# First attention of a two-layer transformer kernel: half-query units, two shared PSUM rings, two-bank maxima, 32-row score products

### Which function is being tuned?

```python
q = (X @ Wq).reshape(B, S, 32, 8).transpose(0, 2, 1, 3)      # B=1, S=1024, 32 heads of width 8
k = (X @ Wk).reshape(B, S, 8, 8).transpose(0, 2, 1, 3)       # 8 key/value heads
v = (X @ Wv).reshape(B, S, 8, 8).transpose(0, 2, 1, 3)
k, v = jnp.repeat(k, 4, axis=1), jnp.repeat(v, 4, axis=1)    # 4 query heads share one
scores = jnp.einsum('bhqd,bhkd->bhqk', q, k) / np.sqrt(8)
weights = jax.nn.softmax(scores, axis=-1)
out = jnp.einsum('bhqk,bhkd->bhqd', weights, v)
```

### What was edited?

The unit of work becomes half the queries of one group (16 units of 8 steps). The maxima of a unit are 16 pairs of products, each filling two banks and read by one VectorE instruction; 20 pairs run before the first step (all of unit 0 and 4 of unit 1), then two a step. Scores are made straight from `krep` and `qb`, each head in its own 32 rows, in three lots a step, one of them of two heads. Two rings of PSUM banks are shared: banks 0-1 and 2 by scores and query spreading, 3-4 and 5-6 by maxima and turning; bank 7 keeps the values' sum. `vg`, the copy of the values, is gone, and all loops are unrolled.

```diff
-    MAX_BANKS, PVB, TRB = (4, 5), 6, 7
-    FIRST_BANKS = (5, 4, PVB)
+    UNITS, STEPS = KV_HEADS * NH, NJ
+    PAIRS = GQ * NJ // NH
+    LEAD = 4
+    SLOTS, LAG = 4, 2
+    SCORE_BANKS, MAX_BANKS, PVB = (0, 2), (3, 5), 7
+    QA_STEP, QB_STEP, TURN_STEP = 4, 7, 3
...
+                s_heads[u, kt] = ((0, 1), (2,), (3,)) if len(s_place) % 2 == 0 else ((0,), (1, 2), (3,))
...
-                for q in range(4):
-                    cols = slice(half * HALF + q * P, half * HALF + (q + 1) * P)
-                    nc.tensor.matmul(ps[:, TRB, q * P:(q + 1) * P], repq_r[:, par, :], qT[:, pair, cols],
-                                     start=True, stop=False)
-                    last = nc.tensor.matmul(ps[:, TRB, q * P:(q + 1) * P], m4[:, half * 4 + q, :], id_r[:],
-                                            start=False, stop=True)
+                nc.tensor.matmul(ps[:, bank, :], repq_r[:, g % 2, :], qT[:, g // 2, qh * HALF:(qh + 1) * HALF],
+                                 start=True, stop=False)
                 for q in range(4):
+                    last = nc.tensor.matmul(ps[:, bank, q * P:(q + 1) * P], m4[:, u % 2, q, :], id_r[:],
+                                            start=False, stop=(q == 3))
...
+            def max_pair(x):
...
+                bank = m_bank(x)
+                for half in range(NH):
+                    last = nc.tensor.matmul(ps[:, bank + half, :], qa[:, u % 2, j * P:(j + 1) * P],
+                                            kk[g % 2][:, h, half * HALF:(half + 1) * HALF], start=True, stop=True)
+                last.then_inc(max_full, 1)
+            def scores(u, kt, heads):
+                bank = s_bank((u, kt, heads[0]))
+                if kt == 0 and heads[0] == 0:
+                    pe.wait_ge(score_free, s_place["qb", u][0] + 1)
+                for i, h in enumerate(heads):
+                    rows = slice(h * QUAD, (h + 1) * QUAD)
+                    last = nc.tensor.matmul(ps[:, bank + i, :], krep[rows, group_of(u)[0], kt * P:(kt + 1) * P],
+                                            qb[rows, u % 2, :], start=True, stop=True)
+                last.then_inc(score_full, 1)
...
+            for x in range(PAIRS + LEAD):
+                max_pair(x)
+            spread_q_max(0)
+            for u in range(UNITS):
+                for kt in range(STEPS):
...
+                    if kt == QA_STEP and u + 2 < UNITS:
+                        spread_q(u + 2)
+                    if pairs:
+                        max_pair(pairs[0])
+                    if kt == TURN_STEP and u:
+                        turn(u - 1)
+                    if kt == QB_STEP and u + 1 < UNITS:
+                        spread_q_max(u + 1)
+                    scores(u, kt, heads[0])
+                    values(step - LAG, 0)
+                    scores(u, kt, heads[1])
+                    if pairs[1:]:
+                        max_pair(pairs[1])
+                    values(step - LAG, 1)
+                    scores(u, kt, heads[2])
...
+                    for heads in step_heads(u, kt):
+                        n, slot, _ = s_place[u, kt, heads[0]]
+                        bank = SCORE_BANKS[slot]
+                        act.wait_ge(score_full, n + 1)
+                        nc.scalar.activation(probs[:, step % SLOTS, heads[0]:heads[-1] + 1, :],
+                                             ps[:, bank:bank + len(heads), :], ACT.Exp, scale=SCALE)\
+                            .then_inc(score_free, 1)
+                    if kt == LAG - 1 and u:
+                        values_out(u - 1)
...
-                nc.vector.tensor_reduce(mxp[:, j, h, half:half + 1], ps[:, banks[n % len(banks)], :], AX.X, ALU.max)\
-                    .then_inc(max_done, 1)
+                nc.vector.tensor_reduce(nm[:, u % 2, j, h:h + 1], ps[:, bank:bank + 2, :], AX.XY, ALU.max, negate=True)\
+                    .then_inc(max_free, 1)
```

More of the change, by code:

```diff
@@ L512, in attention0_core @@
[L512 to L516, removed]
-        block = ctx.enter_context(nc.Block())
[L519 to L545, removed]
@@ L547, in pair_of @@
-        def pair_of(g, par, pair1):
-            return LASTG // 2 if is_last(g) else (pair1 if par == 0 else pair1 - 1)
+        nm = chip.sb("ac_nm", [P, 2, 4, GQ], ctx=ctx)
+        m4 = chip.sb("ac_m4", [P, 2, 4, P], F32R, ctx)
+        rinv = chip.sb("ac_ri", [P, 2, 4, GQ], ctx=ctx)
+        (score_full, score_free, max_full, max_free, m_ready, pv_mm, o_out, zeroed, order_sem) = (
+            chip.sem("ac_" + s) for s in ("sful", "sfre", "mful", "mfre", "mrdy", "pv", "out", "zero", "ord"))
@@ new lines, in attention0_core, with group_of, max_pairs, s_take @@
+        m4q = m4[:].rearrange("p u q (h r) -> p u q h r", h=GQ)
+        block = ctx.enter_context(nc.Block())
+        def group_of(u):
+            return u // NH, u % NH
+        def max_pairs(step):
+            first = PAIRS + LEAD + 2 * step
+            return [x for x in (first, first + 1) if x < UNITS * PAIRS]
+        s_place, s_heads = {}, {}
+        s_last = [0, 0]
+        def s_take(key):
+            n = len(s_place)
+            s_place[key] = n, n % 2, s_last[n % 2]
+            s_last[n % 2] = n + 1
@@ new lines, in attention0_core @@
+        s_take(("qa", 0))
+        s_take(("qa", 1))
+        s_take(("qb", 0))
+        for u in range(UNITS):
+            for kt in range(STEPS):
+                if kt == QA_STEP and u + 2 < UNITS:
+                    s_take(("qa", u + 2))
+                if kt == QB_STEP and u + 1 < UNITS:
+                    s_take(("qb", u + 1))
+                s_heads[u, kt] = ((0, 1), (2,), (3,)) if len(s_place) % 2 == 0 else ((0,), (1, 2), (3,))
+                for heads in s_heads[u, kt]:
+                    s_take((u, kt, heads[0]))
@@ new lines, in attention0_core @@
+        m_place = {}
+        for x in range(PAIRS + LEAD):
+            m_place[x] = len(m_place)
+        for u in range(UNITS):
+            for kt in range(STEPS):
+                for i, x in enumerate(max_pairs(u * STEPS + kt) or (None,)):
+                    if x is not None:
+                        m_place[x] = len(m_place)
+                    if i == 0 and kt == TURN_STEP and u:
+                        m_place["turn", u - 1] = len(m_place)
+        m_place["turn", UNITS - 1] = len(m_place)
@@ L551, in _, with step_heads, exps_done @@
+        def step_heads(u, kt):
+            return s_heads[u, kt]
+        def exps_done(u, kt):
+            return s_place[u, kt, step_heads(u, kt)[-1][0]][0] + 1
         @block.tensor
         def _(pe):
[L553 to L557, removed]
@@ L574, in turn, with s_bank @@
-            def turn(g, qh):
-                pe.wait_ge(o_out, g * NH + (qh + 1))
-                for q in range(4):
[L578 to L582, removed]
-                if part == 0:
[L586 to L592, removed]
+            def s_bank(key):
+                n, slot, before = s_place[key]
+                if before:
+                    pe.wait_ge(score_free, before)
+                return SCORE_BANKS[slot]
@@ new lines, in m_bank, with spread_q, spread_q_max @@
+            def m_bank(key):
+                n = m_place[key]
+                if n >= 2:
+                    pe.wait_ge(max_free, n - 1)
+                return MAX_BANKS[n % 2]
+            def spread_q(u):
+                g, qh = group_of(u)
+                nc.tensor.matmul(ps[:, s_bank(("qa", u)), :], repq_r[:, g % 2, :],
+                                 qT[:, g // 2, qh * HALF:(qh + 1) * HALF], start=True, stop=True)\
+                    .then_inc(score_full, 1)
+            def spread_q_max(u):
+                g, qh = group_of(u)
+                bank = s_bank(("qb", u))
+                pe.wait_ge(m_ready, u + 1)
+                nc.tensor.matmul(ps[:, bank, :], repq_r[:, g % 2, :], qT[:, g // 2, qh * HALF:(qh + 1) * HALF],
+                                 start=True, stop=False)
+                for q in range(4):
+                    last = nc.tensor.matmul(ps[:, bank, q * P:(q + 1) * P], m4[:, u % 2, q, :], id_r[:],
+                                            start=False, stop=(q == 3))
+                last.then_inc(score_full, 1)
@@ new lines, in max_pair @@
+            def max_pair(x):
+                u, p = divmod(x, PAIRS)
+                g, qh = group_of(u)
+                j, h = divmod(p, GQ)
+                if p == 0:
+                    pe.wait_ge(score_free, s_place["qa", u][0] + 1)
+                if qh == 0 and j == 0:
+                    pe.wait_ge(att.kk_done, g * GQ + h + 1)
+                bank = m_bank(x)
[3 more added lines that the diff above has]
+                last.then_inc(max_full, 1)
@@ L593, in values @@
+            def values(step, part):
+                if step < 0:
+                    return
+                u, kt = divmod(step, STEPS)
+                if part == 0:
+                    pe.wait_ge(score_free, exps_done(u, kt))
+                    if kt == 0 and u:
```

(241 more changed lines are left out.)

39 lines of the change are left out of this document (2 added, 37 removed).

### What does the profiler show before the change?

The page is one execution under the profiler, slowest core; times in us unless marked ns, Lnnn a source line. Parts: engine busy times, 40 slices in busy tenths (PEclk is TensorE's granted clock), DMA queues, the critical chain, the costliest instruction groups (busy, mean ns, idle before and its releaser), DMA issues. The chain is left out here.

```text
span 1316.0 us, 19444 instructions
## 1 busy us (share of the span) xinstructions
PE 1243.6 (94%) x6688; PEld 842.8 (64%) x6688; DVE 877.8 (67%) x1415; ACT 591.8 (45%) x793; POOL 234.3 (18%) x222
## 2 busy tenths in 40 slices
PE   7899999989999999979999989999999887999997
PEld 7645555545554454347888868787878655777775
DVE  5596777767877777065555576465747377777776
ACT  2405665656665666833222255454535251333332
POOL 2400101010101000012444300000000042544441
PEclk9858999999999999997999999999999998999999
DMA  3000000000000000021111010000000010111110
GB/s 122 1 0 0 1 1 2 1 1 1 1 1 2 1 1 1 1 86 36 40 45 48 1 29 17 0 16 0 4 0 1 0 54 25 40 40 40 42 38 32
DMA packets 20271, 25.44 MB, mean 19 GB/s; under 512 B 6129, under 2 KB 13041, under 8 KB 20209
## 3 DMA queue, kind: packets, MB, share of 16 engines
q1 hardware_dynamic: 20208, 24.56, 6.2%
HBM read 23.51 MB, written 1.05 MB: 19 GB/s over the span
## 5 line engine op out<-in xcount | busy, mean ns | idle before, releaser
L741 DVE TENSOR_REDUCE ac_mxp<-ps 128x1 f32<-128x512 f32 x512 | 346.8, 690 | 100.8 <-PE ps L555 99.8
L717 ACT ACTIVATE ac_p<-ps 128x1024 f32<-128x1024 f32 x256 | 262.3, 1025 | 172.5 <-PE ps L645 172.5
L555 PE MATMUL ps<-a_kk,ac_qa 128*128 128x512 f32 x512 | 239.4, 489 | 2.8 <-ACT ac_qa L692 1.3
L555 PEld LDWEIGHTS ps<-a_kk,ac_qa 128*128 128x128 f32 x512 | 101.8, 199 | 128.1 <-DVE ac_mxp L741 97.6
L645 PE MATMUL ps<-ac_qb,a_kk 128*128 128x512 f32 x512 | 167.6, 409 | 6.6 <-POOL a_kk L801 6.3
L1249 ACT ACTIVATE e_hh<-e_hf 128x512 fp32r<-128x512 f32 x102 | 64.6, 633 | 239.8 <-DVE e_hf L1283 129.5
L595 PE MATMUL ps<-ac_p,ac_vg 128*32 128x256 f32 x2048 | 163.2, 392 | 0.9 <-ACT ac_ot L708 0.5
L1289 DVE TENSOR_TENSOR e_hl<-e_hf,e_hh 128x512 fp32r<-128x512 f32 x96 | 79.8, 831 | 75.3 <-ACT e_hh L1249 75.3
L645 PEld LDWEIGHTS ps<-ac_qb,a_kk 128*128 128x128 f32 x512 | 93.3, 192 | 27.7 <-issue 17.6
L315 PE MATMUL ps<-h_hi,e_wh 128*128 128x512 f32 x272 | 108.0, 397 | 0.0
L315 PE MATMUL ps<-h_lo,e_wh 128*128 128x512 f32 x272 | 107.6, 396 | 0.0
(11 more groups left out here) (273 smaller groups left out, 2011.9 us busy)
## 6 DMA issues: line engine op xcount, KB each, us to landing
e_raw<-in_experts SPq DMA_DIRECT2D x34, 256.0 KB, 2.6
e_raw<-in_experts SPq DMA_DIRECT2D x17, 384.0 KB, 3.0
mo_w<-in_wmod SPq DMA_DIRECT2D x2, 1536.0 KB, 8.4
x_tok<-in_x SPq DMA_DIRECT2D x2, 512.0 KB, 4.4
out_x<-s_o SPq DMA_DIRECT2D x2, 512.0 KB, 3.1
ap_rk<-in_rep_k SPq DMA_DIRECT2D x1, 512.0 KB, 8.4
b_wraw<-in_wq SPq DMA_DIRECT2D x4, 128.0 KB, 2.2
b_wraw<-in_wk SPq DMA_DIRECT2D x4, 128.0 KB, 2.3
```

The lines of the kernel that those rows point to most:

```text
L555: nc.tensor.matmul(ps[:, banks[n % len(banks)], :], qa[slot][:, j * P:(j + 1) * P], kk[slot][:, h, half * HALF:(half + 1) * HALF], start=T ...
L717: nc.scalar.activation(probs[:, step % SLOTS, 2 * pair:2 * pair + 2, :], ps[:, 2 * pair:2 * pair + 2, :], ACT.Exp, scale=SCALE)\
L741: nc.vector.tensor_reduce(mxp[:, j, h, half:half + 1], ps[:, banks[n % len(banks)], :], AX.X, ALU.max)\
```

### How fast was the old version?

| what | value |
|---|---|
| median of the timed runs | 1314.47 us |
| profiled execution: own time / span | 1317.89 us / 1316.0 us |
| TensorE busy, share of the span | 1243.6 us, 94% |
| VectorE busy | 877.8 us, 67% |
| ScalarE busy | 591.8 us, 45% |
| maximum over one bank (L741) | 512 of 690 ns |
| exponential over two banks (L717) | 256 of 1025 ns |
| copy of the values' sum out of PSUM (L708), from 60 us to 560 us | 15 of 595 ns |
| maximum products (L555), score products (L645) | 512 each |
| value products of 256 columns (L595) | 2048 |

### Did it help?

The kernel now needs 1.3% more time.

The changed kernel is slower: the ratio of its time to that of the kernel before is 1.0134 (95% interval 1.007 to 1.0198), with 1328.02 and 1336.55 us against 1314.32 us, the median of four executions. Two other executions of it took 1413.71 and 1454.63 us, at a lower mean clock of TensorE (0.906 and 0.875, against 0.974 and 0.963), which makes its median 1375.13 us; the ratio leaves them out and so tells the change at its best. The profiled execution (1336.55 us) has a span of 1334.7 us, 18.7 us longer than that of before (1316.0 us).

A forecast was written before the change was run, and what follows sets the result against it. VectorE's maxima bound the start, TensorE the steps. Start 11 + steps 15 + unit ends 9 - wait for the values' sum 7 = 28 us less, giving 1286 us, range 1262 to 1314.

The forecast's parts named there:

- The step would lose 0.12 us: Attention steps, 3.38 us each: two heads' scores stream together, saving about 0.12 us a step, 15 us over 128 steps.
- The strongest way to the other side: Steps: 32-row products don't overlap, three more shape switches cost 0.1 us each; 1339 us; chance of slower 0.12.
- The second head would start 0.11 us late: Two-head score lot in a step: second head starts 0.11 us late, leaving about 0.12 of 0.23 us saved.
- The start would come 16 us earlier: Maxima before the first step: 20 two-bank maxima replace 64 one-bank ones, so scores start near 88 us, 16 us earlier.
- Unit ends: Between units: fewer waits for the single spreading bank and shorter spreading, 9 us less.
- the wait for the copied values' sum: Next unit's first value products wait for the sum's copy: about 0.5 us in 15 units, 7 us more.
- The clock: TensorE's clock: half clock was reckoned with for the start's ring filling; no term allows for a fall later.
- 24 more maximum products in the steps: Steps: 24 one-bank products move in from the start, 0.23 us each less some overlap, 5 us more.

### Why was the prediction wrong?

The main cause of the slowdown: TensorE pays 0.16 to 0.19 us each time the shape in which its array works changes (128 rows by 128 columns for the maxima, 32 rows for the new scores, 32 columns for the values), and the new step changes it seven times instead of four. The changes of a step cost 1.27 us where they cost 0.67, 0.60 us more, of which 0.23 us comes back because two heads in different rows stream together, so a step takes 3.75 us where it took 3.38. Over the 118 steps that have maxima that is about 44 us. With the 128-row score products put back in the changed kernel, the step measured 3.39 us and the kernel 1301.1 us, against 1331.4 us on the same chip; with the 32-row products kept and the step only regrouped to four changes, it measured 3.00 us and the kernel 1285.5 us. In the kernel before, score products cut to 32 rows and nothing else changed made the half-step grow from 1.69 to 1.86 us.

This explains the best executions. In four of its eight the changed kernel took 1413.7 to 1454.6 us, at mean clocks of 0.906 to 0.874: 82 us and more above the 1331.4 us that it took at 0.970, which is more than the 44 us of the steps. I put that down to the clock; no profile of these four was taken (the last section has what the other profiles show).

- *The step would lose 0.12 us.* This is the step that failed: it grew by 0.37 us, a miss of some 60 us. The prediction took the 1.69 us of the old half-step as pure streaming and said that the timeline showed no price for today's switches. The same trace did show one: a single maximum product between score and value products took 0.33 us, where one among its like takes 0.23; eight value products took 0.57 us between other shapes and 0.43 us in a row; and two score products took 0.66 us between value products and 0.46 us beside maxima. Each old step already held four changes, 0.7 us of its 3.38.
- *The strongest way to the other side* (slower, 1339 us, chance 0.12). It named this mechanism, with 0.1 us for each of three more changes and no overlap of the heads. The count was right; the price is 0.18 us, and the heads do overlap. That its 1339 us lies near the measured 1336.55 is luck in part: the two errors make 0.30 us a step of what is 0.37, and it took 128 steps where 118 have maxima. It was given too small a chance, because the claim that changes are free was not checked against the spacings above.
- *The second head would start 0.11 us late.* Wrong on the good side: lots of one, two and three heads all take 0.42 to 0.44 us, so a second head costs at most 0.01 us there.
- *The start would come 16 us earlier.* Right: the scores began 19.2 us earlier, at 1.27 us for two banks where 1.3 was estimated; the other 3 us come from the first maximum, which began at 58.65 us instead of 61.79.
- *Unit ends* were to give 9 us and lose 7 for the wait for the copied values' sum, 2 us net. The net gain was 10 us: beside its eight steps a unit took 2.1 us before (29.17 less 8 x 3.38) and 1.5 us after (31.49 less 8 x 3.75), and that with the wait in it, which measured 3.2 us. Missed was another gain: before, TensorE stood still twice, for 3.4 and 2.9 us, until padded keys were written. The changed kernel has no such wait, and neither has it with scores that read the padded keys again, so the new order removed it and not the rows; which part of the order did is open.
- *The clock* was taken to stay at 1.00. In the profiled execution it fell to 0.50 around the last unit, where no maxima are left, which I estimate at 10 us; the execution that ended at 1328.02 us had a higher mean clock, and was slower than before all the same.

Together, in the profiled execution: -19 (start), -6 (padded keys), +5 (24 more maximum products in the steps), +44 (the 118 steps with maxima), -5 (the last ten steps, without maxima, need 2 x 0.99 us at full clock where the old ones took 2 x 1.23), -3 (the old kernel's first steps were at half clock), -10 (unit ends) and +10 (clock) make +16, where 18.7 was measured. The terms are estimates from the timelines, and the rest of 3 us is unexplained.

The Trainium skill bears on both halves. "TensorEngine Tiling (Array Packing)", section Tiling Modes, says that changing the tiling mode drains TensorE, with no figure; these runs agree that a change costs time, at 0.16 to 0.19 us each; whether that is a drain alone they don't show. "TensorE: Matmul & The Clock Gate", Part 3, says that matmuls in different row groups overlap almost wholly; the lots of one to three heads in 0.42 to 0.44 us agree.

### What carries over to other kernels?

Count how often the shape of the array changes in a TensorE-bound loop before counting rows or columns saved. A product that uses a quarter of the rows can pay only where others of its shape stand beside it, and here it did not pay even then: with the step regrouped, 32-row scores took 3.00 us a step and 1285 us in all, 128-row scores 3.03 and 1264. Grouping products of one shape was worth more (1264 us against 1301) than making them small. To price a change, compare a group's spacing between other shapes with what the same products add in a long row, which a tail or a prologue of the same trace often shows.

### What did the hardware show that was not expected?

Where 32-row products stand between other shapes, TensorE does not easily get its full clock back, although the rows call it busy throughout. In eight executions the changed kernel had a mean clock of 0.874 to 0.974, and the old order with 32-row scores 0.767 to 0.864 in four. With 128-row scores in the new order it was 0.972 to 0.976 in all four, with the step regrouped 0.952 to 0.962 (32 rows) and 0.968 to 0.972 (128 rows), and the kernel before stayed at 0.959 to 0.964 in the seven beside them.

The clearest pair is the kernel before and the same kernel with 32-row scores. Both stand still for about 3 us at a group's first score products, until padded keys are written. Before, after the first such wait, TensorE came back at half clock (0.63 us for a product that takes 0.40) and was at full clock again within 4 us:

```profile
280.16 0.85 PE L645 MATMUL ps<-ac_qb,a_kk 128*128 128x512 f32 x2 [3.39 <-POOL a_kk L801]
280.81 0.63 PE L555 MATMUL ps<-a_kk,ac_qa 128*128 128x512 f32 x1
...
283.83 0.49 PE L555 MATMUL ps<-a_kk,ac_qa 128*128 128x512 f32 x1
```

With 32-row scores both falls in the steps also came with such a wait (3.0 and 3.2 us, at 316 and 482 us), but the clock then stayed at 0.50 for 88 and for 194 us, with TensorE busy 88.20 of 88.20 us and 194.00 of 194.00 us. Its three rises in the steps, at 179, 408 and 681 us, each came with or right behind the four 128\*128 products that turn an output; another such four, at 352.6 us, brought none. The changed kernel's fall at 559 us came after a wait of 0.64 us. So it is the return that 32-row lots between changes of shape delay; a fall without a wait in front is not shown.

Whether the changes themselves or the fewer streaming columns hold the clock down was not tried apart. With the same 32-row products regrouped to four changes a step, the clock stood at 1.00 from 100 to 490 us although TensorE rested some 4% of that time, which points at the changes and does not prove it. "TensorE: Matmul & The Clock Gate", Part 1, of the Trainium skill says that the gate follows how busy the array has been; a busy share of 30.00 in 30.00 us at clock 0.50 shows that the busy rows of a profile don't tell that.
